# Attention 2 in 64x64 tiles, the folded query product in 32-column tiles, bias rows in row quarters, a third head buffer and new orders

### Which function is being tuned?

```python
x = x + tanh(g_xattn[0]) * L0_xattn(layernorm(x), ctx, ctx)   # 32 heads of 8, softmax over 64 keys
x = x + tanh(g_ffn[0])   * L0_ffn(layernorm(x))               # ternary weights, silu(gate) * val, biases
x = x + tanh(g_xattn[1]) * L1_xattn(layernorm(x), ctx)        # 16 heads, latent, below
x = x + tanh(g_ffn[1])   * L1_ffn(layernorm(x))               # 8 experts of 176, top 2
# L1_xattn
q = x @ Wq.T;  q_r = (q @ w_kc_q) @ W_qr
k_r = rope(ctx) @ W_kr
scores = softmax(q_r @ k_r.T)                                 # no scale
out = ((scores @ rope(ctx)) @ w_kc_kv.T) @ Wo.T
```

### What does the change do?

Scores of attention 2: each 128x128 block-diagonal product becomes products of its two nonzero 64x64 blocks, four of them on different row and column halves of the array, into two banks (4 and 6) for both sequences at once; contexts likewise, into banks 5 and 7, bank 5 being also that of the output product. Only the nonzero blocks of `kbd` and `vbd` are then read, and only a part of them is zeroed. `a_product` is cut in four 32-column tiles. The raw biases are loaded early to six rows in each of the four row quarters, scaled and split there by GpSimd and VectorE, and `f_prod` multiplies two quarters into two banks ahead of the main products. A third head buffer lies in `w1T` and `w2T` before they are filled. The layouts of the selector matrices, of `cf` and `cT` follow, the warming matmuls start after a shorter wait, and all orders are new.

```diff
-        bgv = sb("bgv", [P, 2 * HID], BF16)
+        bgv = sb("bgv", [P, 512], BF16)
+        brow = sb("brow", [P, 512])
         rpart = sb("rpart", [P, 2, P], BF16)
-        rcol = sb("rcol", [16, 2])
-        bpart = sb("bpart", [16, 3, P], BF16)
...
+        fold1, fold2 = (x[:, :, :, :].rearrange("p a b n -> p (a b n)").bitcast(F32) for x in (w1T, w2T))
+        fold1 = [fold1[:, a:b] for a, b in ((0, 512), (512, 768), (768, 1792), (1792, 2816))]
+        fold2 = [fold2[:, a:b] for a, b in ((0, 256), (256, 1280))]
+        heads_in = [(dq_in[:, n], et_in[:, n], cq_in[:, n], wq_in[:, n], ckv_in[:, n], wo_in[:, n]) for n in range(2)]
+        heads_in.append((fold1[0][0:QC].rearrange("p (h c r) -> p h c r", h=GROUP, c=2),
+                         fold1[1].rearrange("p (a r i) -> p a r i", a=GROUP // 2, r=2),
+                         fold1[2][0:QC].rearrange("p (h c k) -> p h c k", h=GROUP, c=2),
+                         fold1[3].rearrange("p (h n) -> p h n", h=GROUP),
+                         fold2[0].rearrange("p (h i) -> p h i", h=GROUP),
+                         fold2[1].rearrange("p (h n) -> p h n", h=GROUP)))
+        heads_in.append(heads_in[0])
+        HOME, LOADS = (0, 1, 2, 0), (1, 1, 1, 2)
...
+        SCORE3, CONTEXT3 = [4, 6], [5, 7]
+
+        def tokens_in(t):
+
+            return bank[2 if t else 0][:, 0:2 * P]
+
+        def of_batch(x, b):
+
+            return x.rearrange("p (k b n) -> p k b n", k=4, b=2)[:, :, b]
...
+                n = HOME[g]
+                dq, et, cq = heads_in[g][0:3]
+                if g == 3:
+                    sp.wait_ge(m_v, 1)
                 else:
-                    sp.wait_ge(m_ez, p + 1)
-                sp.dma_start(dq_in[:, p], d["Dq"][g]).then_inc(m_ldu[p], 16)
-                sp.dma_start(cq_in[:, p], d["Cq"][g]).then_inc(m_ldu[p], 16)
+                    sp.wait_ge(m_ez, n + 1)
+                sp.dma_start(dq, d["Dq"][g]).then_inc(m_ldu[n], 16)
+                sp.dma_start(cq, d["Cq"][g]).then_inc(m_ldu[n], 16)
                 for r in range(2):
-                    sp.dma_start(et_in[RR * r:RR * r + RR, p, :, r, :], d["ET"][g][:, r]).then_inc(m_ldu[p], 16)
+                    sp.dma_start(et[RR * r:RR * r + RR, :, r, :], d["ET"][g][:, r]).then_inc(m_ldu[n], 16)
...
             def bias_in():
 
-                sp.wait_ge(q_bias, 10)
-                for row, part in enumerate((0, 1, 2, 0, 1, 0)):
-                    sp.dma_start(bgv[row:row + 1, :].rearrange("o (r n) -> o r n", r=16), bpart[:, part, :]).then_inc(ld_bias, 16)
+                sp.wait_ge(f_rz, 1)
+                for q in range(4):
+                    sp.dma_start(brow[32 * q:32 * q + 6, :], d["bias"][q]).then_inc(ld_bias, 16)
 
...
-                pe.wait_ge(m_ldw[p], 48 * (g // 2 + 1))
+                pe.wait_ge(m_ldw[HOME[g]], 48 * LOADS[g])
                 for c in range(2):
                     for h in range(GROUP):
-                        last = pe.matmul(bank[2][:, (c * GROUP + h) * CD:(c * GROUP + h + 1) * CD], wq_in[:, p, h, c * P:(c + 1) * P],
-                                         vsb[:, h, :], start=True, stop=True)
+                        for q in range(4):
+                            last = pe.matmul(bank[2][32 * q:32 * q + 32, (c * GROUP + h) * CD:(c * GROUP + h + 1) * CD],
+                                             heads_in[g][3][:, h, c * P + 32 * q:c * P + 32 * q + 32], vsb[:, h, :], start=True, stop=True)
                 last.then_inc(m_a, 1)
...
-            def f_prod(k, j):
-
-                made, done, into = ((f_gp, f_sil, GATE2), (f_vp, f_h, VAL2))[k]
+            def f_prod(j):
 
                 def f(t, p):
                     pe.wait_ge(f_xe, t + 1)
                     if t:
-                        pe.wait_ge(done, 2 * t + j - 1)
+                        pe.wait_ge(f_sil, 2 * t + j - 1)
+                        pe.wait_ge(f_h, 2 * t + j - 1)
                     else:
-                        pe.wait_ge(q_bf, k + 1)
-                        pe.wait_ge(ld_bias, 96)
-                        if k == 0 and j == 0:
+                        pe.wait_ge(q_bf, 2)
+                        pe.wait_ge(q_bias, 4)
+                        if j == 0:
                             pe.wait_ge(a_mx, 4 * TILES)
-                        elif k == 0:
+                        else:
                             pe.wait_ge(a_nm, TILES)
-                        else:
-                            pe.wait_ge(a_exp, 4 * TILES)
-                    dst = bank[into[j]][:, :]
-                    cols = slice(k * HID + j * 512, k * HID + (j + 1) * 512)
-                    for c in range(2):
-                        pe.matmul(dst, xqT[:, p, c, :], wgv[:, c, cols], start=(c == 0), stop=False)
-                    pe.matmul(dst, rqT[:, p], bgv[:, cols], start=False, stop=True).then_inc(made, 1)
+                        pe.wait_ge(a_exp, 4 * TILES)
+                    into = (bank[GATE2[j]], bank[VAL2[j]])
+                    for k in range(2):
+                        rows = slice(64 * k + 32 * j, 64 * k + 32 * j + 32)
+                        pe.matmul(into[k][:, :], rqT[rows, p], bgv[rows, :], start=True, stop=False)
+                    for k in range(2):
+                        cols = slice(k * HID + j * 512, k * HID + (j + 1) * 512)
+                        for c in range(2):
+                            last = pe.matmul(into[k][:, :], xqT[:, p, c, :], wgv[:, c, cols], start=False, stop=(c == 1))
+                        last.then_inc((f_gp, f_vp)[k], 1)
                 return f
 
             def f_htrans(t, p):
...
-            def l_scores(b):
-
-                def f(t, p):
-                    if b == 0:
-                        pe.wait_ge(l_nm, t + 1)
-                        pe.wait_ge(l_kl, 2)
-                        pe.wait_ge(l_ql, 2 * t + 2)
-                    if 2 * t + b:
-                        pe.wait_ge(l_exp, 2 * t + b)
-                    else:
-                        pe.wait_ge(ld_halves, 16)
-                        pe.wait_ge(f_h, 2 * TILES)
-                    dst = bank[4][:, :].rearrange("p (k n) -> p k n", k=8)
-                    for n, (kp, qp) in enumerate(((0, 0), (0, 1), (1, 0))):
-                        pe.matmul(dst, kbd[:, t, kp, b], qa[:, p, qp, :, 64 * b:64 * b + 64], start=(n == 0), stop=False)
-                    for k in range(PAIRS1):
-                        last = pe.matmul(bank[4][:, 64 * k:64 * k + 64], sel1[:, k, :], nm3[:, p, 64 * b:64 * b + 64],
-                                         start=False, stop=(k == PAIRS1 - 1))
+            def l_scores(t, p):
+
+                pe.wait_ge(l_nm, t + 1)
+                pe.wait_ge(l_ql, 2 * t + 2)
+                if t:
+                    pe.wait_ge(l_exp, 2 * t)
+                else:
+                    pe.wait_ge(l_kl, 2)
+                    pe.wait_ge(ld_halves, 16)
+                    pe.wait_ge(f_h, 2 * TILES)
+                    pe.wait_ge(f_he, TILES)
+                for n, (kp, qp, b) in enumerate((kp, qp, b) for kp, qp in ((0, 0), (0, 1), (1, 0)) for b in range(2)):
+                    for r in range(2):
+                        rows = slice(64 * r, 64 * r + 64)
+                        for c in range(2):
+                            pe.matmul(of_batch(bank[SCORE3[r]][64 * c:64 * c + 64], b), kbd[rows, t, kp, b, rows],
+                                      qa[rows, p, qp, 4 * c:4 * c + 4, 64 * b:64 * b + 64], start=(n == 0), stop=False)
+                for r in range(2):
+                    for k in range(4):
+                        last = pe.matmul(bank[SCORE3[r]][:, k * P:(k + 1) * P], sel1[:, r, k, :], nm3[:, p], start=False, stop=(k == 3))
                     last.then_inc(l_s, 1)
-                return f
 
             def l_sums(t, p):
...
-            def l_recips(b):
-
-                def f(t, p):
-                    if b == 0:
+            def l_recips(c):
+
+                def f(t, p):
+                    if c == 0:
                         pe.wait_ge(l_rl, 2 * t + 2)
-                    if 2 * t + b:
-                        pe.wait_ge(l_re, 2 * t + b)
+                    if 2 * t + c:
+                        pe.wait_ge(l_re, 2 * t + c)
                     else:
-                        pe.wait_ge(f_he, TILES)
+                        pe.wait_ge(l_te, 1)
+                        pe.wait_ge(l_tl, 1)
                     for k in range(PAIRS1):
-                        last = pe.matmul(bank[6][:, 64 * k:64 * k + 64], selr[:, b, k, :], rr3[:, p],
+                        last = pe.matmul(bank[0][:, 64 * k:64 * k + 64], selr[:, c, k, :], rr3[:, p],
                                          start=True, stop=True)
                     last.then_inc(l_rb, 1)
                 return f
 
-            def l_weighted(b):
-
-                def f(t, p):
-                    if b == 0:
-                        pe.wait_ge(l_vl, 2)
-                    if 2 * t + b:
-                        pe.wait_ge(l_c, 2 * t + b)
```

(143 more changed lines are left out.)

462 lines of the change are left out of this document (204 added, 258 removed).

### What did one profiled run look like?

One profiled execution on the slowest core, in us unless ns is written; L12 is line 12 of the kernel. 1 busy time (PEld: TensorE's weight loads), 2 busy tenths in 40 slices (PEclk: granted clock), 3 DMA queues, 4 the chain that ended last, 5 costly groups with the idle time before them and its releaser, 6 DMA issues.

```text
span 158.4 us, 4446 instructions; the slowest of 8 cores (154.5 to 158.4 us)
## 1 busy us (share of the span) xinstructions
PE 143.2 (90%) x1670; PEld 105.5 (67%) x1670; DVE 113.9 (72%) x274; ACT 113.4 (72%) x218; POOL 90.6 (57%) x167
## 2 busy tenths in 40 slices
PE   2973998998899979999999799999899999999993
PEld 0251545846645465878777557777479999999982
DVE  6595497979749939989886596946977787964341
ACT  3427699998999537867469898778649989546520
POOL 6606341683275784774464737686557386586660
PEclk9999699999999999999999999999999999999999
DMA  6799999992069993000274600000000000010000
GB/s 121 163 276 319 309 253 333 263 412 72 5 175 272 264 231 123 4 0 0 50 320 105 263 0 4 4 0 4 2 4 0 0 6 4 0 37 2 33 33 33
DMA packets 6948, 17.83 MB, mean 113 GB/s; under 512 B 2000, under 2 KB 3536, under 8 KB 6160
## 3 DMA queue, kind: packets, MB, share of 16 engines
q1 hardware_dynamic: 6928, 17.56, 37.9%
HBM read 17.00 MB, written 0.52 MB: 111 GB/s over the span
## 4 chain that ended last, share of the span: by engine, by line
PE 58%; DMA 12%; DVE 8%; ACT 7%; SPq 7%; issue 4%; POOL 2%; DVEq 0%; POOLq 0%
PE bank L1435 9%; PE bank L1480 8%; DMA arena<-in_w 6%; DMA arena<-in_Wo 6%; PE bank L1263 6%; PE bank L1376 5%; PE bank L1068 4%; PE bank L1311 3%; PE bank L1360 3%; SPq L453 3%; PE bank L1205 2%; PE bank L1232 2%; PE bank L1113 2%; PE bank L1457 1%; PE bank L1036 1%
## 5 line engine op out<-in xcount | busy, mean ns | idle before, releaser
L213 POOL TENSOR_TENSOR arena<-arena,half 128x1 f32<-128x1 f32 x16 | 10.7, 671 | 14.2 <-DVE arena L202 14.2
L1435 PE MATMUL bank<-arena,w1T 128*128 128x128 f16 x264 | 16.3, 219 | 0.0
L1480 PE MATMUL bank<-w2T,arena 128*128 128x256 f16 x132 | 15.7, 272 | 0.1
L688 POOL TENSOR_TENSOR arena<-arena 128x512 f16<-128x512 f32 (+1 forms) x12 | 12.6, 1058 | 5.3 <-ACT arena L973 5.3
L1036 PE MATMUL bank<-wA 128*128 128x512 f16 x36 | 12.7, 487 | 3.1 <-DVE wA L1546 3.1
L1435 PEld LDWEIGHTS bank<-arena,w1T 128*128 128x128 f16 x264 | 15.2, 98 | 0.1
L1632 DVE TENSOR_REDUCE arena<-bank 128x8 f32<-128x512 f32 x16 | 10.7, 687 | 5.9 <-PE bank L1113 5.9
L1480 PEld LDWEIGHTS bank<-w2T,arena 128*128 128x128 f16 x132 | 12.7, 98 | 1.8 <-POOL arena L688 0.4
L1263 PE MATMUL bank<-arena,wA 128*128 128x128 f16 x192 | 12.4, 219 | 0.7 <-DVE arena L1758 0.6
L696 POOL TENSOR_TENSOR arena<-arena 128x512 f16<-128x512 f32 x8 | 9.6, 1209 | 5.1 <-ACT arena L925 5.1
L961 ACT ACTIVATE arena<-bank,late 128x128 f32<-128x128 f32 x44 | 12.3, 386 | 0.3 <-PE bank L1435 0.3
(11 more groups left out here) (206 smaller groups left out, 385.5 us busy)
## 6 DMA issues: line engine op xcount, KB each, us to landing
arena<-in_w SPq DMA_DIRECT2D x3, 1024.0 KB, 13.0
arena<-in_Wq SPq DMA_DIRECT2D x4, 512.0 KB, 9.4
arena<-in_Wo SPq DMA_DIRECT2D x4, 512.0 KB, 11.4
arena<-in_Cq SPq DMA_DIRECT2D x4, 384.0 KB, 8.9
arena<-in_w1T SPq DMA_DIRECT2D x1, 1408.0 KB, 7.0
arena<-in_w2T SPq DMA_DIRECT2D x1, 1408.0 KB, 7.5
halves<-in_halves SPq DMA_DIRECT2D x1, 1280.0 KB, 15.3
arena<-in_Dq SPq DMA_DIRECT2D x4, 192.0 KB, 8.4
```

The costliest lines, as they stand in the source:

```text
L213: g.tensor_tensor(ln.rs[:, p, :], ln.ve[:, p, :], half[:, :], ALU.pow).then_inc(ln.rstd, 1)
L688: g.tensor_tensor(hs[:, p, 1, part], hf[:, p, part], hs[:, p, 0, part], ALU.subtract).then_inc(e_hs, 1)
L1435: last = pe.matmul(bank[HID4[(p + c) % 2]][:, (j - j0) * P:(j - j0 + 1) * P], w1T[:, wp, k, j * P:(j + 1) * P], xT4[:, p, xp, k, :], start ...
L1480: last = pe.matmul(bank[OUT4[t]][:, 0:D], hs[:, p, hp, j * P:(j + 1) * P], w2T[:, wp, j, :], start=False, stop=(j == EB - 1 and n == 2))
```

### How long did it take before?

| | |
|---|---|
| median of 3 runs | 160.22 us (158.65 to 160.49) |
| the profiled execution, span | 158.4 us on its slowest core (cores 154.5 to 158.4) |
| TensorE busy | 143.2 us, 90% |
| VectorE, ScalarE, GpSimd busy | 113.9, 113.4, 90.6 us |
| chain of waits by engine | TensorE 58%, DMA 12%, VectorE 8%, ScalarE 7%, DMA queue 7% |
| scores L1311, contexts L1360, folded product L1068, bias L1206 | 6.6, 6.5, 7.8, 6.1 us busy |

### Faster or slower?

Run time went up by 8.8%.

| | before | after |
|---|---|---|
| median, same chip | 159.44 us (158.35 to 160.49) | 171.73 us (171.59 to 172.09) |
| ratio | | 1.088, 95% interval 1.081 to 1.094 |
| profiled execution, span | 158.4 us | 170.3 us (cores 168.4 to 170.3) |
| TensorE busy, idle | 143.2, 15.2 us | 140.6, 29.7 us |
| VectorE, ScalarE, GpSimd busy | 113.9, 113.4, 90.6 us | 123.9, 114.4, 94.9 us |

A forecast was written before the change was run, and what follows sets the result against it. The prediction took TensorE to bound the kernel where the change acts. Savings on scores and contexts, folded product, bias rows and bias issues summed to 9.0 us, less 2.5 us given back: 153.7 us, range 150.0 to 158.5 us.

The forecast's parts named there:

- TensorE bounds the kernel, so less TensorE work is less time: Attention 2's stage, 86 to 114 us: TensorE busy 26.3 of 28 us, so what counts is TensorE time.
- a wait of 1.2 us for TensorE's largest: TensorE's largest wait behind the warm-up, for the output weights of a head group, was put at 1.2 us.
- Scores and contexts of a tile: Attention 2: four 64x64 tiles at once instead of 128x512 products, between minus 5.2 and minus 2.1 us, taken as minus 3.6.
- The folded product: Folded query product in 32-column tiles: minus 0.4 to 0.8 us a group, minus 2.4 us over four groups.
- A pair of bias rows: Bias rows, 0.22 us 16 times: pairs in separate row quarters halve that, minus 1.8 us.
- The six serial DMA issues of the biases: Bias issues ahead of the next group's weights go away, worth the 1.2 us wait at most.
- The give-back of 2.5 us: Attention 2: scores need both banks empty, contexts wait for the previous tile's residual (bank 5); 2.5 us lost again.
- The new orders have few waits to win back: Engine orders and third buffer: TensorE's waits are few, so little time can be gained there; no size of its own.
- The strongest rival named by the prediction: Attention 2: small tiles do not overlap and serial bank 5 idles TensorE; 160 us, within 2% (chance 0.18).
- The chance of 0.05 for slower: Whole kernel: chance 0.05 of slower, against 0.77 for faster by over 2% and 0.18 for within 2%.

### Why was the prediction wrong?

The prediction was 153.7 us, faster by 4%; measured were 171.7 us, slower by 8.8%.

**Main cause.** The change lets tiles of attention 2 share banks that they did not share: the tokens of a tile go to the bank of the first pass of the tile before it (bank 2), and the contexts to the bank of the output product of the tile before it (bank 5). That chains the tiles one behind the other. The stretch from attention 2's first tokens to its last output product took 54.9 us before and 65.4 us after, that is 10.5 of the 11.9 us; what is ahead of it grew by 3.2 us, and the rest of the experts, up to the end of their output, fell from 30.7 to 28.8 us. That the sharing lengthens this stretch is shown by two runs that have the code of the change in the orders of the kernel before: with the banks shared, 192.6 us and 79.8 us for the stretch; with only these two banks put apart, and the items that had to come later for them put back, 168.05 us and 54.6 us. Part of that difference is TensorE's clock, 0.83 in the one stretch and 1.00 in the other. How much of the change's own 10.5 us the sharing makes is not measured, only estimated. Five sets of orders with the banks shared, the change's own among them, had 62.4 to 66.7 us in the stretch, a set re-made for the banks apart had 57.3. That makes 5 to 8 us (62.4 or 65.4 less 57.3). About 3 us of the 10.5 are one badly placed instruction, below. And orders that don't fit lengthen the stretch without any sharing: the old code, its banks apart, took 75.5 us for it in the orders of the change.

**TensorE bounds the kernel, so less TensorE work is less time: this step failed.** The prediction read from 26.3 busy of 28 us in attention 2 that only TensorE time counts. TensorE's work did fall, but what an engine at 94% loses is then decided by what its next item waits for. In the change TensorE's busy time fell by 2.6 us and its idle time grew by 14.5 us. With the banks apart, the attention 2 stretch had 3.7 us less busy time than before (48.7 against 52.4) and was shorter by 0.3 us only. The kernel before with just the folded product in column tiles had that product 2.9 us cheaper and took 159.8 us against 158.6: on the slowest core the idle time ahead of the product had grown from 1.3 to 4.2 us, 2.6 of them for the DMA of the head group's weights. On four cores without such a wait the saving did arrive in part: the fastest core of an execution took 152.9 us instead of 154.1. The prediction also took a wait of 1.2 us for TensorE's largest behind the start; the trace before has one of 2.2 us, in attention 1.

**The savings by part were about right, but for the bias rows.** Scores and contexts of a tile were 0.79 and 0.82 us instead of 1.32 and 1.30, so 4 us over four tiles (3.6 forecast). The folded product was 1.12 us instead of 1.73, so 2.4 us (2.4 forecast). A pair of bias rows took 0.32 instead of 0.44 us, so about 1 us over eight pairs (1.8 forecast; pairs do not take half). The six serial DMA issues of the biases, priced at 1.2 us by the wait behind them, went with that wait, but not for free: the biases must now be scaled early on GpSimd and VectorE, and where their DMA stood four places later in the queue, TensorE waited 10.3 us in attention 1 in one run and 13.2 us in another.

**The give-back of 2.5 us was the term most wrongly sized.** The estimate above puts the sharing at 5 to 8 us in the change's own orders; it was worth 25.2 us in the old ones. The prediction knew of the contexts that wait for the residual of the tile before, and put that and the two score banks at 2.5 us. It did not see the tokens in bank 2. The trace after shows what such a sharing looks like: tokens of tiles 1 to 3 at 82.4, 91.2 and 100.4 us, 1.3 to 1.5 us behind the last halves of the first passes, where they stood at 74.4, 78.5 and 91.7; and the query products that follow start 8.2 and 8.6 us apart instead of 6.7 and 6.5.

**"The new orders have few waits to win back" was no bound on what they can cost.** With one 0.15 us instruction of VectorE moved ahead of the router, the code of the change took 168.7 us, 3.1 us less, with 62.4 us for attention 2. Three other sets of orders for it gave 168.6, about 173.6 and 176.7 us, and the old code in the new orders about 194. So orders move this kernel by more than all the tile savings together. This part lies within the 11.9 us, beside the banks; the two are not additive, since an order decides how much a shared bank costs.

**The strongest rival named by the prediction was half right.** It said that a serial bank 5 would leave TensorE idle, and gave it 160 us. It paired that with small tiles that do not overlap, which they do, and even so it was 12 us too low.

**The chance of 0.05 for slower** rested on the large share of TensorE's busy time as if it were a reserve. A stream that is full has no room for a new dependency, which is an argument for a wide range and not for a safe gain.

What stays open: no run had the banks apart and the biases loaded early enough. The two with the banks apart took 168.05 and 179.8 us as whole kernels, so no run shows that the loss can be undone, or that the small tiles then win anything over the kernel before. Bank 2 and bank 5 were not put apart one at a time. Ahead of attention 2 the change lost 3.2 us on the slowest core (73.4 against 70.2). The kernel before had its slowest core late there: its other seven start attention 2 at 66.1 to 68.3 us, and all eight of the change at 72.9 to 73.5. So most cores lost 5 to 7 us ahead of attention 2, and no run isolates the cause; in the trace of the change the first transposition comes at 10.8 instead of 8.7 us, behind 23 warming matmuls instead of 11. The doubled time of some VectorE operations, told below, was not varied by itself.

### What carries over to other kernels?

Before you count what cheaper matmuls save, write down for each accumulation bank who writes it and who reads it, tile by tile, and look for a pair of neighbouring tiles that the change joins; a bank of its own for each can be worth more than the columns saved. A new order hides such a dependency. Look at when an item starts relative to the tile before, and at the period between tiles, not only at the waits. On a kernel with hand-given orders price the order itself as a risk of several per cent in both directions, and follow each load that a change makes earlier to the queue place it now holds.

### What did the runs show of the hardware?

Some VectorE operations with two operands in on-chip buffers took up to five times their usual time when a GpSimd operation was running. The router's first comparison, ns minimum, median, maximum of four, before and after:

```profile
L1814 DVE TENSOR_TENSOR arena<-arena x4: 224/232/260, 116.9 to 138.4; 128x64 f32<-128x64 f32 x4
```

```profile
L1839 DVE TENSOR_TENSOR arena<-arena x4: 226/680/968, 122.1 to 148.8; 128x64 f32<-128x64 f32 x4
```

Nothing in the operation changed, only what GpSimd did meanwhile; in tile 0 the two comparisons took 0.97 and 1.13 us while GpSimd split two 128x512 matrices. It goes the other way too: the power L212, 0.56 us when alone, took 1.73 us beside VectorE's L1890. The two comparisons of the four tiles took 6.0 us in all instead of 1.8, which is 4.2 of the 10.0 us by which VectorE's busy time grew. The Trainium skill, "SBUF — State Buffer", section "Who interferes with whom", has VectorE and GpSimd share a port pair that is an exclusive lock, and has a VectorE instruction with two buffer inputs contend with a GpSimd instruction that reads the buffer; the trace agrees, with 0.22 us becoming 0.97 to 1.13. That a VectorE instruction with at most one such input is spared agrees as well: the comparison's neighbour L1835, which reads a bank and one buffer, took 0.16 us beside the same GpSimd operation.

The Trainium skill, "PSUM — Partial Sum Buffer", section "PSUM bank collisions raise a hardware error", says that two engines must not access one bank in the same quadrant at once, even where the columns differ. That no run here shows. The semaphores of this kernel keep to it, and so a shared bank turns into waiting.

Small tiles on different rows and columns of the array do overlap: 24 products of 64x64 with 256 columns took 0.79 to 0.86 us, 33 to 36 ns each, against about 270 ns for one from start to end.

TensorE's granted clock, 1.00 over most of the run, fell to about half for some microseconds behind stretches in which TensorE had waited: 0.53 in the four microseconds after 128 us in the change (after 2.17 busy of the 4 us before), and 0.83 on average over attention 2 with the banks shared in the old orders, where it was busy 60.9 of 79.8 us; with the banks apart, 48.7 of 54.6 us, it was 1.00. The same products were 12.2 us longer busy in the slow one, so part of the 25.2 us is work done at the lower clock.
